# Bias rows written into PSUM by ScalarE in place of bias matmuls, the loop over pairs written out, and a program of its own for GpSimd

## The diff under test

- The hardware loops of all engines are gone; all 16 pairs are written out, and semaphore waits are constants. The words with `-` belong to the pair before (the same stages that were carried).
- The bias matmuls are gone, and so is GpSimd's addition to `z`. For each of the 32 value products of a pair ScalarE copies the bias row (broadcast to 128 partitions in SBUF) into the bank ahead of the product, and TensorE accumulates onto it (`start=False`).
- In `project` and both scores only the first matmul of a bank has `start=True`.
- At the start TensorE writes each bank once with zeros, and ScalarE waits for this and for the load of all bias rows before its first stage.
- GpSimd has an order of its own. The orders of TensorE, VectorE and ScalarE are those of before, with the `seed_` words added to ScalarE's.

```diff
+SEED = "seed_"
+SEEDED = {VALUE: lambda l: l, LEFT: lambda l: 3 * l - 4, SELF: lambda l: 3 * l - 3, RIGHT: lambda l: 3 * l - 2}
...
     "act": """
+        turn/in/0 finish/3/0/0- project/0/0/0 seed_value/0/0/0 project/0/0/1 project/0/0/2 seed_value/0/0/1
+        value/0/0/0 turn/in/1 attend/0/0 value/0/0/1 project/0/1/0 seed_value/0/1/0 project/0/1/1 project/0/1/2
...
+        finish/1/0 turn/1/0 attend/1/1 seed_value_right/2/0/0 value/1/1/1 seed_value_left/2/0/0 score/2/0
+        seed_value_left/2/0/1 value_right/2/0/0 seed_value_right/2/0/1 value_left/2/0/0 seed_value_self/2/0/0
+        value_left/2/0/1 turn_probs/2/0 seed_value_self/2/0/1 value_right/2/0/1 value_self/2/0/0 finish/1/1
...
+    "pool": """
+        finish/3/0/0- merge/3/1/0- stats/3/1/0- context/0/0 finish/3/1/0- context/0/1 attend/1/0 context/1/0
+        stats/1/0 attend/1/1 context/1/1 stats/1/1 merge/2/0 merge/2/1 merge/3/0 stats/3/0
+    """,
...
-        def run(engine, pair, order):
-
-            pair(0, first_order(order))
-            with engine.Fori(1, PAIRS) as i:
-                pair(i, order)
-            pair(PAIRS, [item for item in order if item in CARRIED])
...
             for n in range(AHEAD):
                 load_chunk(n)
-            sp.dma_start(bias_f[0:NBIAS], bias_d).then_inc(bias_loaded, 16)
-            sp.dma_start(bias_f[NBIAS:2 * NBIAS], bias_d).then_inc(bias_loaded, 16)
             for n in range(AHEAD, 8):
                 load_chunk(n)
             load_xT(1, 0)
             load_adj(0, 0)
+            sp.dma_start(bias_rows[:, :, :], bias_d.partition_broadcast(P)).then_inc(bias_loaded, 16)
             sp.dma_start(ln_cols[:, :, :, :], lncol_d).then_inc(const_loaded, 16)
             sp.dma_start(ln_rows[:, :, :, :], lnrow_d.partition_broadcast(P)).then_inc(const_loaded, 16)
-            sp.dma_start(self_rows[:, :, :], bias_d[3:7:3, :].partition_broadcast(P)).then_inc(const_loaded, 16)
...
-                    ins = nc.tensor.matmul(out, st, mv, start=(done == 0), stop=(done == len(first + last) - 1))
+                    ins = nc.tensor.matmul(out, st, mv, start=(fresh and done == 0),
+                                           stop=(done == len(first + last) - 1), skip_group_check=not fresh)
...
-            def values(i, item, w, bias=None):
+            def values(i, item, w):
+
                 _, l, s, r = item
                 featured(i, item)
-                out = bank(i, item)
-                product(out[:, 0:D],
-                        [features(s, k, tile(r)) + weight(w, k, slice(0, D)) for k in range(KC)]
-                        + ([] if bias is None else [(pick[:, bias, :], bias_pair[:, :])])).then_inc(gemm_filled, 1)
+                pe.wait_ge(seeded, SEED_AT[i, item] + 1)
+                out = gemm_ps[GEMM_AT[i, item] % GEMM_BANKS]
+                product(out[:, 0:D], [features(s, k, tile(r)) + weight(w, k, slice(0, D)) for k in range(KC)],
+                        fresh=False).then_inc(gemm_filled, 1)
...
+            def seed(i, item):
+
+                k = GEMM_AT[i, item]
+                if k >= GEMM_BANKS:
+                    act.wait_ge(gemm_free[k % GEMM_BANKS], k // GEMM_BANKS)
+                nc.scalar.copy(gemm_ps[k % GEMM_BANKS][:, 0:D], bias_rows[:, SEEDED[item[0]](item[1]), :])\
+                  .then_inc(seeded, 1)
...
             for n in range(AHEAD):
                 chunk_hi(n)
-            run(act, pair, TAKES["act"])
+            act.wait_ge(bias_loaded, 16)
+            act.wait_ge(bits_set, 2)
+            for i, item in PROGRAM["act"]:
...
-                    if stage == SELF:
-                        released(pool, now, item)
-                        gp.tensor_tensor(z[s][:, g, :], z[s][:, g, :], self_rows[:, l - 2, :],
-                                         ALU.add).then_inc(self_ready, 1)
```

More of the change, by code:

```diff
@@ L32 @@
 WEIGHT = "weight"
-BIAS = "bias"
+SEED = "seed_"
+SEEDED = {VALUE: lambda l: l, LEFT: lambda l: 3 * l - 4, SELF: lambda l: 3 * l - 3, RIGHT: lambda l: 3 * l - 2}
 PROGRAMS = {
     "pe": """
[L37 to L47, removed]
@@ new lines @@
+        turn/in/0 context/3/1/0- project/0/0/0 project/0/0/1 project/0/0/2 value/0/0/0 score/0/0/0 turn/in/1
+        score/0/0/1 value/0/0/1 project/0/1/0 project/0/1/1 context/0/0 project/0/1/2 value/0/1/0 score/0/1/0
+        turn/0/0 score/0/1/1 value/0/1/1 project/1/0/0 project/1/0/1 context/0/1 project/1/0/2 value/1/0/0
+        score/1/0/0 turn/0/1 score/1/0/1 value/1/0/1 project/1/1/0 project/1/1/1 context/1/0 project/1/1/2
+        value/1/1/0 score/1/1/0 score/1/1/1 turn/1/0 value/1/1/1 score/2/0 context/1/1 value_right/2/0/0
@@ new lines @@
+        value_left/2/0/0 value_left/2/0/1 turn_probs/2/0 value_right/2/0/1 value_self/2/0/0 context/2/0 turn/1/1
+        value_self/2/0/1 score/2/1 value_left/2/1/0 value_left/2/1/1 value_right/2/1/0 value_self/2/1/1 turn/2/0
+        value_right/2/1/1 value_self/2/1/0 turn_probs/2/1 score/3/0 context/2/1 value_left/3/0/0
+        value_left/3/0/1 value_right/3/0/0 turn/2/1 value_right/3/0/1 value_self/3/0/0 value_self/3/0/1
+        turn_probs/3/0 score/3/1 context/3/0 value_left/3/1/0 value_left/3/1/1 value_right/3/1/1
@@ L48 @@
         value_self/3/1/0
     """,
[L50 to L57, removed]
+    "dve": """
+        turn/in/0 finish/3/0/0- merge/3/1/0- project/0/0/0 project/0/0/1 project/0/0/2 value/0/0/0 score/0/0/0
+        norm/3/1/0- turn/in/1 score/0/0/1 resid/3/1/0- attend/0/0 value/0/0/1 stats/3/1/0- project/0/1/0
+        project/0/1/1 context/0/0 project/0/1/2 finish/3/1/0- norm/0/0 value/0/1/0 score/0/1/0 turn/0/0
+        score/0/1/1 attend/0/1 value/0/1/1 project/1/0/0 project/1/0/1 context/0/1 project/1/0/2 norm/0/1
+        value/1/0/0 score/1/0/0 turn/0/1 score/1/0/1 attend/1/0 value/1/0/1 project/1/1/0 project/1/1/1
+        context/1/0 norm/1/0 resid/1/0 project/1/1/2 stats/1/0 value/1/1/0 score/1/1/0 finish/1/0 score/1/1/1
+        turn/1/0 value/1/1/1 attend/1/1 score/2/0 context/1/1 norm/1/1 mask/2/0 resid/1/1 value_right/2/0/0
+        value_left/2/0/0 value_left/2/0/1 turn_probs/2/0 value_right/2/0/1 stats/1/1 value_self/2/0/0 finish/1/1
+        turn/1/1 value_self/2/0/1 merge/2/0 score/2/1 value_left/2/1/0 value_left/2/1/1 mask/2/1
@@ new lines @@
+        merge/2/1 value_left/3/0/0 value_left/3/0/1 mask/3/0 value_right/3/0/0 turn/2/1 value_right/3/0/1
+        value_self/3/0/0 value_self/3/0/1 turn_probs/3/0 score/3/1 merge/3/0 value_left/3/1/0 norm/3/0
+        value_left/3/1/1 mask/3/1 resid/3/0 value_right/3/1/0 value_self/3/1/1 value_right/3/1/1 turn_probs/3/1
+        value_self/3/1/0 stats/3/0
+    """,
+    "pool": """
+        finish/3/0/0- merge/3/1/0- stats/3/1/0- context/0/0 finish/3/1/0- context/0/1 attend/1/0 context/1/0
+        stats/1/0 attend/1/1 context/1/1 stats/1/1 merge/2/0 merge/2/1 merge/3/0 stats/3/0
@@ L81, in stage_of, with ahead @@
 def stage_of(word):
-    stage, layer, stream, part = (word.split("/") + ["0"])[:4]
+    stage, layer, stream, part = (word.rstrip("+-").split("/") + ["0"])[:4]
     return stage, -1 if layer == "in" else int(layer), int(stream), int(part)
-TAKES = {engine: [stage_of(word) for word in text.split()] for engine, text in PROGRAMS.items()}
-CARRIED = [(FINISH, LAYERS - 1, 0, 0)] + [(k, LAYERS - 1, 1, 0) for k in (CONTEXT, MERGE, NORM, RESID, STATS, FINISH)]
+def ahead(word):
+    return {"+": 1, "-": -1}.get(word[-1], 0)
+TAKES = {engine: [(ahead(word), stage_of(word)) for word in text.split()] for engine, text in PROGRAMS.items()}
 NW = 12
@@ L91, with written_out @@
 AHEAD = 2 * KC
-def first_order(order):
-    chunks = list(range(AHEAD, CHUNKS))
+def written_out(engine):
+    chunks = list(range(AHEAD, CHUNKS)) if engine in ("act", "dve") else []
     out = []
[L97 to L106, removed]
+    for turn in range(-1, PAIRS + 1):
+        for later, item in TAKES[engine]:
+            i = turn + later
+            if not 0 <= i < PAIRS:
+                continue
+            out.append((i, item))
+            if i == 0 and item[0] in (TURN, PROJECT, VALUE):
+                n = 1 if item[0] != TURN and item[3] else 2
+                out += [(0, (WEIGHT, c, 0, 0)) for c in chunks[:n]]
+                del chunks[:n]
@@ L107, in first_order @@
     return out
+PROGRAM = {engine: written_out(engine) for engine in TAKES}
 def ordinals(engine, kinds, which=lambda item: True):
[L111 to L116, removed]
@@ L129, in steps @@
[L129 to L135, removed]
+    items = [at for at in PROGRAM[engine] if at[1][0] in kinds and which(at[1])]
+    return {at: n for n, at in enumerate(items)}
+GEMM_AT = ordinals("pe", GEMMS)
+SEED_AT = {(i, (item[0][len(SEED):],) + item[1:]): n
+           for n, (i, item) in enumerate(at for at in PROGRAM["act"] if at[1][0].startswith(SEED))}
@@ new lines @@
+HI_AT = ordinals("act", (PROJECT, VALUE, LEFT, RIGHT))
+TURN_AT = ordinals("pe", (TURN, TURN_PROBS), lambda item: item[1] >= 0)
```

(199 more changed lines are left out.)

273 lines of the change are left out of this document (60 added, 213 removed).

## The computation

```python
# couple 1, for l in 0, 1
m_left, m_right = h @ W_left[l].T, h @ W_right[l].T          # project
u = where(upper or diagonal, h @ m_left.T, h @ m_right.T) / sqrt(384)   # score
att = exp(u) * adj / (sum + 1e-10)                           # attend
h = relu(layer_norm(att @ (h @ W_lin[l].T + b_lin[l])))      # value, context, norm
# couple 2, for l in 0, 1 (layers 2 and 3 of the kernel)
a = softmax(h @ h.T / sqrt(384)) * adj                       # score, mask
hl, hs, hr = h @ wl.T + bl, h @ ws.T + bs, h @ wr.T + br     # value_left, value_self, value_right
ctx = (attn * upper) @ hl + diag(attn) * hs + (attn * lower) @ hr
h = relu(layer_norm(ctx))
# after each couple: x = layer_norm(x + h)
```

## The kernel as it stood

| | before |
|---|---|
| time, median of 3 | 2184.45 us (2182.88 to 2185.42) |
| profiled execution, its own time / its span | 2182.57 us / 2180.9 us |
| TensorE matmul busy | 2098.0 us, 13632 matmuls |
| VectorE busy | 1505.5 us |
| ScalarE busy | 852.0 us, 1797 instructions |
| GpSimd busy | 371.4 us, 592 instructions |
| granted TensorE clock, mean | 0.996 of full speed |

### One profiled run, no edit

The page is one execution under the profiler, slowest core; times in us unless marked ns, Lnnn a source line. Parts: engine busy times, 40 slices in busy tenths (PEclk is TensorE's granted clock), DMA queues, the critical chain, the costliest instruction groups (busy, mean ns, idle before and its releaser), DMA issues.

```text
span 2180.9 us, 41392 instructions
## 1 busy us (share of the span) xinstructions
PE 2098.0 (96%) x13632; PEld 2059.0 (94%) x13632; DVE 1505.5 (69%) x4207; ACT 852.0 (39%) x1797; POOL 371.4 (17%) x592
## 2 busy tenths in 40 slices
PE   7999999999999999999999999999999999999997
PEld 7999999999999999999999999999999999999997
DVE  7777667676677766777676776767767676676766
ACT  5343433334433443333434334343343433434333
POOL 0121112111121121111211112111121211112112
PEclk9999999999999999999999999999999999999998
DMA  6110010100101010010100101001010010100000
GB/s 200 41 46 22 23 45 16 52 16 24 44 15 52 22 31 31 16 52 23 31 30 16 59 15 45 17 26 48 15 45 23 23 45 15 45 23 23 31 1 15
DMA packets 57198, 74.18 MB, mean 34 GB/s; under 512 B 3840, under 2 KB 54288, under 8 KB 56976
## 3 DMA queue, kind: packets, MB, share of 16 engines
q1 hardware_dynamic: 53392, 58.63, 8.5%
q0 software_dynamic: 3584, 12.58, 1.8%
HBM read 58.62 MB, written 12.58 MB: 33 GB/s over the span
## 4 chain that ended last, share of the span: by engine, by line
PE 84%; DVE 8%; issue 5%; ACT 1%; DMA 0%; DVEq 0%; SPq 0%; POOL 0%; ACTq 0%
PE gemm_ps L361 65%; PE ctx_ps L361 14%; PE turn_ps L461 3%; PE turn_ps L447 2%; DVE small L776 2%; DVE arena L827 1%; DVE hT L690 1%; DVE arena L838 1%; DVE proj L681 1%; DVE small L780 1%; DVE arena L813 0%; DVE arena L761 0%; ACT probsT L609 0%; DVE x_mid L801 0%; DVE junk L758 0%
## 5 line engine op out<-in xcount | busy, mean ns | idle before, releaser
L361 PE MATMUL gemm_ps<-w_hi,hT 128*128 128x384 f32 x3072 | 874.2, 339 | 0.0
L361 PEld LDWEIGHTS gemm_ps<-w_hi,hT 128*128 128x128 f32 x3072 | 562.9, 188 | 0.1
L361 PE MATMUL gemm_ps<-w_lo,hT 128*128 128x384 f32 x1536 | 516.4, 336 | 0.0
L361 PE MATMUL gemm_ps<-hT,w_hi 128*128 128x256 f32 x2304 | 417.1, 282 | 20.3 <-DVE hT L690 20.2
L361 PEld LDWEIGHTS gemm_ps<-hT,w_hi 128*128 128x128 f32 x2304 | 360.7, 189 | 24.8 <-issue 23.2
L548 ACT CAST proj<-gemm_ps 128x512 fp32r<-128x512 f32 (+1 forms) x320 | 174.8, 546 | 474.0 <-PE gemm_ps L361 473.9
L996 POOL TENSOR_TENSOR small<-small,exps 128x2 f32<-128x2 f32 x192 | 143.8, 749 | 1099.1 <-DVE small L795 457.7
L361 PE MATMUL gemm_ps<-hT,w_lo 128*128 128x256 f32 x1152 | 324.6, 282 | 0.0
L361 PEld LDWEIGHTS gemm_ps<-w_lo,hT 128*128 128x128 f32 x1536 | 288.9, 188 | 0.0
L361 PE MATMUL ctx_ps<-val,probsT 128*128 128x386 f32 x1344 | 282.5, 342 | 1.2 <-issue 0.7
L681 DVE TENSOR_TENSOR proj<-gemm_ps,proj 128x512 fp32r<-128x512 f32 (+1 forms) x320 | 201.0, 632 | 78.4 <-ACT proj L548 78.4
(11 more groups left out here) (97 smaller groups left out, 2540.2 us busy)
## 6 DMA issues: line engine op xcount, KB each, us to landing
xT_in<-xT_dram SPq DMA_DIRECT2D x32, 384.0 KB, 3.5
x_in<-x_dram SPq DMA_DIRECT2D x32, 384.0 KB, 3.0
out_dram<-arena POOLq DMA_DIRECT2D x32, 384.0 KB, 3.0
adj<-adj_dram SPq DMA_DIRECT2D x32, 256.0 KB, 2.7
adjT<-adjT_dram SPq DMA_DIRECT2D x32, 256.0 KB, 3.1
sym<-adjT_dram SPq DMA_DIRECT2D x32, 256.0 KB, 3.9
x_mid<-w_dram SPq DMA_DIRECT2D x28, 192.0 KB, 2.4
arena<-w_dram SPq DMA_DIRECT2D x8, 192.0 KB, 4.4
```

Of the source, the lines that this page charges most:

```text
L361: ins = nc.tensor.matmul(out, st, mv, start=(done == 0), stop=(done == len(first + last) - 1))
```

## Expected

TensorE was taken to bound the kernel nearly everywhere. From 2184.5 us, minus 68 (matmuls) and 29 (loop), plus 10 (writes) and 11 (start), gave 2108 us, range 2084 to 2134.

## On the chip

Slower: a run takes 1.1% more time than it did.

| | before | after |
|---|---|---|
| time, median | 2184.93 us | 2209.62 us (2208.31 to 2210.03) |
| ratio to before | | 1.0111, 95% interval 1.0093 to 1.0128 |
| span of the profiled execution | 2180.9 us | 2207.9 us |
| matmuls | 13632 | 13252 |
| mean granted TensorE clock | 0.996 | 0.998 |

What follows compares the result with a forecast made beforehand.

Steps and rivals of the forecast that it cites:

- The cost of the writes: ScalarE's bias writes, each waiting for VectorE to free the bank and TensorE for the write: 0.6 us a pair, 10 us allowed.
- ScalarE's capacity: 512 bias-row writes at about 0.48 us, some 245 us on an engine busy 852 us, fit in sum.
- The bias matmuls, forecast to give 68 us: On TensorE, dropping 384 bias matmuls of 128x384, each worth 0.177 us, saves 68 us.
- count almost in full: TensorE is busy 2098 of 2181 us, so matmuls taken from it shorten the kernel by nearly their whole time.
- The loop, forecast to give 29 us: TensorE's idle time at the loop's turn, ahead of context/3/1 and the first projection: straight code returns nearly all of 29 us.
- give nothing: GpSimd's additions lie off the path, so removing them saves no time.
- The start, forecast to cost 11 us: ScalarE waits for a 1.57 MB bias broadcast; its cast of hT moves from 9.1 to some 23 us; 11 us allowed.
- The strongest way to end slower: Bias writes waiting for banks delay ScalarE's casts; TensorE stalls some 8 us a pair, about 2225 us; chance of slower 0.03.

## Looking back

### Why the prediction was right or wrong

It was wrong: 2108 us were forecast, 2209.6 us came, 25 us more than before where 76 us less were expected. The main cause of the measured outcome is the order of waiting that ScalarE's bias writes bring in, two ways. TensorE may not begin a value product before the write, and the write stands behind late stages in ScalarE's queue; and ScalarE stands still at a write whose bank is not free, which makes its own casts late. With all pairs written out and neither bias writes nor bias matmuls the kernel took 2112.6 us; with 512 copies of the same size in the same places but no waits 2119.5 us; with ScalarE's waits for the banks added 2147.3 us; with TensorE's waits too, which is the changed kernel, 2209.6 us. So waiting costs 90 us, of which 62 are TensorE's own wait, and moving two of the 32 writes of a pair ahead of the stages they stood behind gave 44.7 us back (2165.0 us, which is 0.9% faster than before).

- **The cost of the writes was the step that failed.** It was put as "0.6 us in each pair, 10 us". The three steps measured 6.9 + 27.8 + 62.3 = 97.0 us, about 6.1 us in each pair. The reasoning named both waits ("the bank must first be freed by VectorE, and TensorE then waits for the write") but worked out neither: the 0.6 us stood beside waits that the kernel before already had. It never went along ScalarE's list to see what stands ahead of each write. That could be read beforehand: the product value_right/2/1/0 needed nothing late of ScalarE, and its write was put behind the exponentials of score/2/1 and the norm of the other stream. TensorE's matmuls start 1.41 us later there in each pair, 1.51 us ahead of value_self/2/1/0, whose write stood behind turn/2/0, and 0.84 us at a third place of the same kind.
- **ScalarE's capacity:** that about 245 us more "fit in sum" was right. They took 247.7 us, and alone they cost the kernel 6.9 us.
- **The bias matmuls, forecast to give 68 us:** right in kind, too large. With all of them back in an otherwise equal kernel the difference is 46.0 us. A matmul does take about 0.17 us of TensorE (a value product goes from 1.77 to 1.59 us), 24 in a pair some 4.15 us; but a pair gets only 2.89 us shorter, as waits for VectorE and ScalarE at several places grow by the rest. The largest is the transpose of the probabilities of layer 2, which then waits 9.1 us over the run for VectorE. The premise that matmuls taken from TensorE "count almost in full", because it is busy 96% of the time, held for 46 of 66 us.
- **The loop, forecast to give 29 us:** the idle stretches went, as forecast. In the kernel with matmuls in place of the writes, the distance between the matmuls around the loop's turn shrank by 2.98 us a pair, or 45 us over 15 turns, more than the 29. But a pair as a whole got only 2.26 us shorter, 34 us over 15 turns. Most of the difference is that the matmuls of a value product start 176.5 ns apart in the written-out kernel against 174.3 ns in the loop, about 0.7 us over the 312 in a pair; why is not shown. What of the gain belongs to GpSimd's own order or to the additions it no longer makes was not separated, so that these "give nothing" is not shown either.
- **The start, forecast to cost 11 us:** right in kind. ScalarE waits 8.0 us for the load of the 1.57 MB of bias rows; its first cast of hT went from 9.1 to 17.0 us (forecast 23), and the first product from 11.1 to 19.0 us. That is 8 us. The loads came faster than the roughly 220 GB/s that were taken: 358 GB/s between 5 and 17 us of the changed kernel.
- **The strongest way to end slower** was put as "the bias writes, waiting in order for VectorE to free a bank, hold ScalarE's casts back so that TensorE stalls some 8 us in each pair", 2225 us, with a chance of 0.03. The time came within 15 us of it, but that is in the main luck: the mechanism that it names measured 27.8 us, 1.8 us in each pair. The larger part, TensorE waiting straight for a write stuck behind another stage, 62.3 us, was not in its sentence.

With the measured terms the sum is 2184.6 - 46.0 (matmuls) - 34 (loop and GpSimd) + 8 (start) + 6.9 + 27.8 + 62.3 = 2209.6 us. It closes because each run is one step from the next; only the split of -26 us into -34 and +8 is read from the traces.

### What to carry to other kernels

An operation moved to an engine with spare time is not priced by that engine's busy share but by its place in the engine's queue: for each one ask what stands ahead of it, when that is ready, and who now waits for the result. The 512 copies cost 6.9 us where nothing waited, and 97 us with the waits. Here a write had to be prepared ahead of the product, so it belongs where its bank has come free and ahead of any stage that is ready later than that, not next to the product. Both sides count: put too early, it stands waiting for the bank and holds back the casts behind it. And a matmul taken out of a busy TensorE returns its full time only where no other wait ends just behind it: here 46 of 66 us.

### What the runs showed of the hardware

- A ScalarE copy of 128x384 fp32 took 486 ns from SBUF into PSUM and 517 ns from SBUF into SBUF; one of 128x2 into PSUM took 166 ns. The Trainium skill (ScalarE: Activation LUTs, Step-by-step: what each stage is for) says that ScalarE reaches PSUM faster than SBUF. The runs agree, by 31 ns of a copy.
- TensorE added onto rows that ScalarE had written into a bank (512 times, with biases that are not zero), after each bank had been written once by TensorE at the start. The Trainium skill (PSUM — Partial Sum Buffer, The four PSUM rules) says that a matmul without the first flag adds where the bit of an element is set and overwrites where it is not, and that only TensorE changes these bits. The sums of the changed kernel agree with the first half; no run here tries a bit that is not set.
- At the turn of the hardware loop the matmuls lost 1.83 us a turn ahead of the context product and 1.06 us more up to the first projection; both are gone in the kernel with all pairs written out and matmuls in place of the writes. GpSimd's order changed with it, so the loop's share is not separated.
- The matmuls of a value product started 174.3 ns apart on average in the looped kernel and 176.5 to 176.7 ns apart in every written-out one (means over pairs 3 to 14). The cause is open.
- In the kernel before, the granted clock fell to 0.50 twice, for 3.4 us each, after TensorE had stood idle for 1.89 and 2.16 us at the loop's turn. After the twelve other such stretches, 1.88 us or shorter, it did not fall. Six matmuls of 386 columns then took 1.93 us, 0.32 us each against 0.177 us at the higher level. The kernels with written-out pairs had neither these idle stretches nor a fall before their last matmul.
- A profile can put a wait down to the wrong engine when two candidates end 0.1 us apart: 22.1 us "DVE hT L693" were the wait for ScalarE's write, and fell to 0.2 us when that write was moved.
